# Row-max scores of an attention kernel dealt out head by head between the key scores, causal query tiles in reverse

## The edit

The two heads of a unit are issued apart. In step v the unit scores are: after key score 0 the second head of the unit before this step's pair (at v = 0 that of unit 15, which belongs to the group before), after key score 2 the first head of unit 2v, after key score 3 the second head of unit 2v and the first of unit 2v + 1. Before, unit 2v stood after key score 0 and unit 2v + 1 after key score 2. The causal units go from the last query tile (512 keys) to the first (128 keys). VectorE's program order is left as it was.

```diff
         def a_unit(k):
             y, r = (1, k) if k < 8 else (0, k - 8)
-            qt, pair = r // 2, r % 2
+            qt, pair = (r // 2 if y else QT - 1 - r // 2), r % 2
             return y, qt, pair, (SEQ if y else P * (qt + 1))
...
-            def score_unit(u, b, g, k):
+            def score_unit(u, b, g, k, heads=(0, 1)):
                 y, qt, pair, keys = a_unit(k)
-                pe.wait_ge(a_maxed, AMAX0 + 16 * u + k - 1)
+                if heads[0] == 0:
+                    pe.wait_ge(a_maxed, AMAX0 + 16 * u + k - 1)
                 slot = A_BANK + 2 * (k % 2)
-                for s in range(2):
+                for s in heads:
                     h = 2 * pair + s
...
-                mm.then_inc(a_scores, 1)
+                if heads[-1] == 1:
+                    mm.then_inc(a_scores, 1)
...
                         key_scores(b, g, v, 0)
-                        if not (last and g >= 2):
-                            score_unit(G * b + g + 2, ahead_b, ahead_g, 2 * v)
+                        if v == 0 and (g or not first) and not (last and g >= 3):
+                            score_unit(G * b + g + 1, b + (g + 1) // G, (g + 1) % G, 15, (1,))
+                        elif v and not (last and g >= 2):
+                            score_unit(G * b + g + 2, ahead_b, ahead_g, 2 * v - 1, (1,))
                         key_scores(b, g, v, 1)
...
                         key_scores(b, g, v, 2)
                         if not (last and g >= 2):
-                            score_unit(G * b + g + 2, ahead_b, ahead_g, 2 * v + 1)
+                            score_unit(G * b + g + 2, ahead_b, ahead_g, 2 * v, (0,))
                         key_scores(b, g, v, 3)
+                        if not (last and g >= 2):
+                            score_unit(G * b + g + 2, ahead_b, ahead_g, 2 * v, (1,))
+                            score_unit(G * b + g + 2, ahead_b, ahead_g, 2 * v + 1, (0,))
```

## The program it belongs to

```python
def _L0_xattn_ref(x, cross_input, ...):
    q = _heads(x @ Wq + bq); k = _heads(x @ Wk + bk); v = _heads(x @ Wv + bv)
    att = jnp.einsum('bhqd,bhkd->bhqk', q, k) * scale
    att = jnp.where(causal[None, None], att, -jnp.inf)
    y = jnp.einsum('bhqk,bhkd->bhqd', jax.nn.softmax(att, axis=-1), v)
    ...
    attc = jnp.einsum('bhqd,bhkd->bhqk', qc, kc) * scale
    y = y + jnp.einsum('bhqk,bhkd->bhqd', jax.nn.softmax(attc, axis=-1), vc)
    ...
    return y @ Wp + bp
...
x = x + jnp.tanh(g_xattn[0]) * _L0_xattn_ref(_layernorm(x, axis=-1), ctx_512, ...)
x = x + jnp.tanh(g_ffn[0]) * _L0_ffn_ref(_layernorm(x, axis=-1), ...)
```

## Baseline

| | |
|---|---|
| time, median of 3 runs | 825.69 us (823.3 to 829.02) |
| the profiled execution | 824.11 us, span 822.4 us |
| granted TensorE clock | 0.991 |
| PE busy | 773.2 us (94%) |
| VectorE busy | 436.8 us (53%) |
| ScalarE busy | 394.0 us (48%) |
| key scores L1207, 512 | 168.8 us, mean 344 ns |
| max scores L1192, 512, and mask L1195, 256 | 139.3 us and 51.2 us, mean 340 and 219 ns |
| products with the values L1221, 1024 | 115.9 us, mean 524 ns |
| exponentials L550, 512 | 252.1 us, mean 520 ns |
| maxima L726, 256 | 255.1 us, mean 1022 ns |

### Profiler output for the unedited kernel

One profiled execution on the slowest core, in us unless ns is written; L12 is line 12 of the kernel. 1 busy time (PEld: TensorE's weight loads), 2 busy tenths in 40 slices (PEclk: granted clock), 3 DMA queues, 4 the chain that ended last, 5 costly groups with the idle time before them and its releaser, 6 DMA issues.

```text
span 822.4 us, 12282 instructions
## 1 busy us (share of the span) xinstructions
PE 773.2 (94%) x4012; PEld 395.1 (48%) x4013; DVE 436.8 (53%) x653; ACT 394.0 (48%) x815; POOL 236.4 (29%) x277
## 2 busy tenths in 40 slices
PE   3998989999999999999999989998999999999993
PEld 1554533333443435343343446555656566656562
DVE  1669897777788676777866126632222222222220
ACT  1443257767767776777767951110232333333331
POOL 2785441211122121221113120473032323232322
PEclk9999999999999999999999999999899999999997
DMA  8486663433432234343220044584123232323221
GB/s 235 150 233 189 161 193 92 98 98 98 105 85 63 68 82 105 99 99 85 65 55 2 9 140 168 167 281 165 35 45 45 45 45 45 45 45 46 44 45 19
DMA packets 58031, 80.06 MB, mean 97 GB/s; under 512 B 8192, under 2 KB 44800, under 8 KB 57984
## 3 DMA queue, kind: packets, MB, share of 16 engines
q1 hardware_dynamic: 49408, 68.13, 29.9%
q0 software_dynamic: 7152, 9.34, 7.0%
q10 hardware_dynamic: 1424, 1.98, 1.0%
HBM read 49.86 MB, written 29.56 MB: 97 GB/s over the span
## 4 chain that ended last, share of the span: by engine, by line
PE 80%; DVE 7%; ACT 5%; issue 4%; DMA 2%; POOL 1%; SPq 0%; DVEq 0%; ACTq 0%; POOLq 0%
PE ps L1357 16%; PE ps L1221 12%; PE ps L1207 12%; PE ps L1371 8%; PE ps L1192 7%; PE ps L1380 7%; DVE maxes L726 4%; PE ps L1167 4%; ACT arena L550 3%; PE ps L1389 3%; PE ps L1364 2%; PE ps L1259 2%; PE ps L1235 1%; PE ps L1346 1%; PE ps L1195 1%
## 5 line engine op out<-in xcount | busy, mean ns | idle before, releaser
L550 ACT ACTIVATE arena<-ps 128x512 f32<-128x512 f32 (+3 forms) x512 | 252.1, 520 | 97.3 <-PE ps L1207 90.6
L726 DVE TENSOR_REDUCE maxes<-ps 128x2 f32<-128x1024 f32 (+3 forms) x256 | 255.1, 1022 | 73.6 <-PE ps L1195 59.2
L1207 PE MATMUL ps<-arena 98*128 98x512 bf16 (+3 forms) x512 | 168.8, 344 | 10.1 <-ACT arena L550 3.8
L1357 PE MATMUL ps<-arena 128*128 x312 | 147.5, 596 | 0.0
L1192 PE MATMUL ps<-arena 96*128 96x512 bf16 (+3 forms) x512 | 139.3, 340 | 3.9 <-DVE maxes L726 3.2
L1207 PEld LDWEIGHTS ps<-arena 98*128 98x128 bf16 x512 | 48.3, 97 | 153.8 <-ACT arena L550 129.5
L1221 PE MATMUL ps<-arena 128*32 128x512 f32 (+3 forms) x1024 | 115.9, 524 | 2.6 <-issue 1.2
L1101 POOL DMA_INDIRECT out<-arena x39 | 60.6, 1553 | 190.3 <-ACT arena L642 187.2
L887 DVE SCALAR_TENSOR_TENSOR arena<-arena,ps 128x512 f32<-128x512 f32 x39 | 26.8, 688 | 139.1 <-ACT arena L631 139.1
L1047 POOL TENSOR_SCALAR_AFFINE_SELECT arena<-arena 128x512 f32<-128x512 f32 x64 | 40.6, 635 | 156.2 <-ACT arena L550 156.2
L1357 PEld LDWEIGHTS ps<-arena 128*128 128x128 f32 x312 | 55.8, 191 | 41.9 <-issue 40.4
(11 more groups left out here) (139 smaller groups left out, 735.7 us busy)
## 6 DMA issues: line engine op xcount, KB each, us to landing
stacks<-arena SPq DMA_DIRECT2D x32, 384.0 KB, 2.6
arena<-stacks SPq DMA_DIRECT2D x64, 192.0 KB, 3.6
arena<-in_We SPq DMA_DIRECT2D x24, 512.0 KB, 8.5
arena<-stacks SPq DMA_DIRECT2D x64, 128.0 KB, 3.5
arena<-routed_rows SPq DMA_DIRECT2D x39, 129.0 KB, 2.1
arena<-stacks SPq DMA_DIRECT2D x64, 64.0 KB, 3.7
routed_rows<-pad SPq DMA_DIRECT2D x9, 387.0 KB, 4.6
xall<-in_x SPq DMA_DIRECT2D x4, 512.0 KB, 8.9
```

What stands on the lines that cost most here:

```text
L550: act.activation(prob[:, v % 4, h, q0:SEQ], ps[:, b_bank(b, g, h)[0], q0:SEQ], ACT.Exp, scale=SCALE).then_inc(exp_done, 1)
L726: dve.tensor_reduce(maxes[:, r, y, 2 * pair:2 * pair + 2, qt], ps[:, slot:slot + 2, 0:keys], AX, ALU.max).then_inc(a_maxed, 1)
L1207: pe.matmul(ps[:, bank, q0:SEQ], stk[0:STACKED, g, 2 * y + 1, h, P * j:P * j + P], stk[0:STACKED, g, 2 * y, h, q0:SEQ], start=True, stop=T ...
L1357: mm = pe.matmul(ps[:, 1 + 2 * m + r % 2], xT[:, r % 2, k], w13[:, e, m, k], start=k == 0, stop=k == KT - 1)
```

## Forecast, written ahead of the run

The prediction took a ring of latencies, no saturated engine, to pace the attention. Net 0.6 us a group over 14 groups, 8.4 us, less 1.5 at new sequences: 825.7 - 8.4 + 1.5 = 818.8; predicted 818 us, range 808 to 829.

## Measured

The kernel now needs 0.86% less time.

With the change the kernel takes 816.97 us (median of 15 runs, 814.35 to 820.18), the kernel before 823.94 us on the same chip (15 runs, 820.95 to 829.02). The ratio is 0.9914, with a 95% interval of 0.9897 to 0.9931: 7.1 us less, at most 8.5 and at least 5.7. Of the 15 executions after, eight had a granted TensorE clock of 0.993 or 0.994 and took 814.35 to 816.97 us, seven had 0.988 and took 819.04 to 820.18; between the lowest time before and the lowest after lie 6.6 us.

The account below looks back on a forecast made before the run.

Parts of the forecast that it names:

- A ring of two score banks sets the pace of the wide steps: Attention steps: no engine saturated; key score 1 needs key score 3's bank from the step before, after two exponentials.
- Wide steps keep their 1.73 us: Wide attention steps, key score 2 to next key score 1: span stays 1.73 us, gaining nothing or up to 0.1 us.
- Narrow steps gain 0.43 and 0.50 us by the reversal: Steps 6 into 7 and 7 into 0: spans fall from 1.68 and 1.55 us to 1.25 and 1.05, 0.9 in all.
- Wide units in step 4 cost 0.15 us: Step 4 of each attention group: wide units there add about 0.15 us, against the causal gain.
- Later maxima cost 0.15 us in steps 0 to 2: Steps 0 to 2 of a group: maxima that finish later add perhaps 0.15 us of waits.
- Each turn of a sequence loses 0.5 us to the later normalization: Three times, at a new sequence: later normalization delays the attention output's transposes, 0.5 us each, 1.5 us less gain.
- Nothing else changes outside the attention: Rest of the kernel, outside the attention: no change in time expected.
- The strongest way to be slower: Six steps of 14 groups: VectorE holds up odd units' first heads by 0.1 to 0.2 us net, giving 834 us.

## Looking back

### Why the prediction was right

The forecast was 818 us, the measurement is 817.0; the sum behind the forecast was 6.9 us less than before, and the measured ratio makes 7.1. Several of its terms were off, and they cancelled, so the closeness is in part luck.

The words used below: a group is eight steps, and "interval 3-4" is the time from the product with the values in step 3 to that in step 4. A plain group has no work of a sequence's end in it. At a turn, the first group of a new sequence (groups 4, 8 and 12), the attention output of the sequence before is transposed and projected too; groups 6 and 10 transpose its normalized rows. "The dealing" is the issuing of a unit's two heads apart, "the reversal" the causal query tiles from the last to the first.

The main cause of the gain is the two parts of the change together. With the reversal alone the kernel took 0.9965 of its time before, with the dealing alone 1.0008, with both 0.9914; in the traces, up to the last product with the values, that is -3.1, +0.7 and -6.5 us. A plain group fell from 23.06 us to 22.80, 22.70 and 22.01.

- **A ring of two score banks sets the pace of the wide steps, and no engine is saturated.** Right in part, and it is why the same matmuls in another order take less time. The ring allows from key score 2 to the next key score 1 one start-up delay and two exponentials. The delay is seen in the wide steps: key score 2 at 284.33 us, its exponential at 284.76, although the next matmul of TensorE starts 0.22 us after one of this width. The Trainium skill, "TensorE: Matmul & The Clock Gate", Part 2, gives a matmul's latency warm as (398 + N) / 2.4 ns, 379 ns for 512 columns, and says that in a row the drain of one matmul overlaps the fill of the next, about 216 ns from start to start for 512 columns; the traces agree, with rows of 0.38 or 0.39 us and starts 0.22 us apart. With one of the two heads of every cross-attention unit left out of the kernel before, the wide intervals 3-4 and 2-3 fell from 3.05 and 3.28 us to the ring's 2.88, and 1-2 did not move. So the ring is the floor, but only 1-2 had stood on it: 0-1, 2-3 and 3-4 lay 0.16, 0.39 and 0.17 us above it through TensorE's work or its order. Interval 2-3, where transposes stand, still takes 3.28 us after the change.
- **Wide steps keep their 1.73 us from key score 2 to the next key score 1, with nothing gained there or up to 0.1 us.** Mis-sized. I counted only how many heads lie between key score 2 and the next key score 1, and these are still four. But the third key score stood behind two of them, so the second exponential started 0.16 us late; of the 1.73 us I could explain 1.6, and this gap was the rest. Now key score 3 starts 0.45 us after key score 2, and the span is 1.57 us. With only that key score moved ahead of the unit, interval 3-4 fell from 3.05 to 2.88 us too. Interval 0-1 gained 0.16 us as well, but only with both parts: it stayed at 2.62 us with that key score moved alone, with the dealing alone and with the reversal alone. With the dealing alone a wide maximum was still running, and the first head of unit 1 started 0.41 us after the head before it instead of 0.22.
- **Narrow steps gain 0.43 and 0.50 us by the reversal.** Measured 0.31 or 0.32 and 0.53. The sum was nearly right, the cause was named by half: reversed alone, the step from 7 to 0 gained only 0.22, because both wide heads of the next group's first unit still stood between the first two key scores. Dealt out, the second head of the last unit stands there, and reversed it has 128 columns: 0.31 us more. This is the clearest place where each part needs the other. (The 1.68 us that I gave for step 6 into 7 ended at a weight load; from matmul to matmul it was 1.73, and it is 1.42 now.)
- **Wide units in step 4 cost 0.15 us.** Measured 0.12, with the dealing; without it, 0.26.
- **Later maxima cost 0.15 us in steps 0 to 2.** Not seen in a plain group: 2.46, 2.73 and 3.28 us are at or below the times before. There are short waits for maxima, 3.3 us over all attention steps in the list of waits, but they lengthen no interval of a plain group. Net a plain group gained 1.06 us where I had 0.6, that is 14.8 us and not 8.4 over 14 groups.
- **Each turn of a sequence loses 0.5 us to the later normalization,** which stands on VectorE behind a maximum that now begins later. This is the term that was furthest off. A turn rose from 25.84 to 26.65 us, where a plain group fell by 1.06: it falls 1.87 us short of the plain gain. Groups 6 and 10 fall 1.54 short of it, which I had not counted at all. Together that takes back 8.7 of the 14.8 us; the remaining 1.4 down to the 4.7 measured lie in groups 5, 9 and 13 and at the start of the attention. Of a turn's 1.87 us, the wait for the normalization is about 0.39: the transposes wait 0.38 us in the trace, and with the normalization moved ahead interval 3-4 fell by 0.39. TensorE's own transposes cost almost nothing before (3.09 and 2.87 us in intervals 3-4 and 4-5 of a turn, 3.05 and 2.85 in a plain group) and are on the path now: with three of four left out these two intervals fell by about 0.33 us each, the work removed. How the other 0.8 us come about was not tested. The two intervals are long for different reasons. Interval 3-4 is 3.88 us with the dealing in either causal order, and 3.40 with the reversal alone. Interval 4-5 follows the reversal, which puts the widest causal units into step 4, where transposes stand: 2.83 us with the dealing alone, 3.30 with the reversal alone, 3.42 with both.
- **Nothing else changes outside the attention.** Wrong by 1.8 us. Two groups have their units in the projections, and reversed they end with two narrow maxima of 0.75 us in all instead of two wide ones of 2.35, ahead of the last projection's work on VectorE. With the reversal alone this stretch took 80.46 us, with the dealing alone 82.27, as before.
- **The strongest way to be slower**, VectorE holding up the first head of every odd unit, did not come about: it would have shown in the wide intervals of plain groups, and they fell or stayed.

In sum: attention 4.7 us less where I had 6.9, projections 1.8 where I had none; together 6.5, and I had 6.9. The number was near for reasons that were only half right: a plain group's gain was put too low by 0.46 us, the loss in the groups with transposes too low by 7.2 us in all, and the projections were left out.

### What to carry to other kernels

Where a short ring of banks joins two engines, ask of every matmul not how many there are between two waits but which of them stands in front of the one that the other engine needs next; moving independent work behind it took 0.17 us off one interval of every plain group (3.05 to 2.88), though done alone it gave most of it back in others. Reorder so that wide filler work meets wide steps, and then look at the steps that have extra work of their own: of the 14.8 us that 1.06 us in each of 14 groups would have made, 8.7 were taken back in the five groups with extra transposes. Two changes of order that gave 0.4% and nothing alone gave 0.9% together, so a part that shows nothing by itself is not yet shown to be useless.

### What the runs showed of the hardware that was not expected

TensorE's clock fell to its lower level for a few microseconds within the attention, in the profiled execution of three of the kernels; in the others it stayed at the higher one there. In the kernel after with six transposes left out at each turn it was granted 1.00 up to 114 us, 0.66 from 114 to 116 and 0.50 or 0.52 up to 125, that is 1.2 instead of 2.4 GHz; between 110 and 114 us TensorE had been busy 2.68 of 4 us, at the passage from the projections to the attention. The run with half of the cross-attention heads left out had 0.52 from 116 to 123 us, at the same passage; in the traces before and after that passage ran at the higher level. Two tables by window (PE, PEld, DVE, ACT and POOL busy, then the granted clock):

```profile
110.00:114.00 4.00, 2.68 (x14) 1.66 (x13) 3.99 (x8) 1.22 (x4) 3.72 (x5) 1.00 0.52 181
114.00:116.00 2.00, 1.65 (x5) 0.68 (x6) 0.00 (x0) 1.76 (x4) 1.88 (x2) 0.66 0.90 283
...
116.00:121.00 5.00, 5.00 (x14) 1.38 (x11) 3.68 (x3) 3.11 (x7) 1.16 (x2) 0.50 0.99 228
121.00:125.00 4.00, 4.00 (x14) 0.88 (x14) 1.41 (x2) 1.74 (x4) 0.00 (x0) 0.52 1.03 270
```

One step interval there reads 4.52 us where it is 2.88 in the full change. The kernel with the normalization moved ahead had the same behind the small router matmuls of group 10, with TensorE recorded as busy all the time:

```profile
363.60:365.00 1.40, 1.40 (x15) 1.40 (x15) 0.49 (x1) 0.28 (x1) 0.63 (x1) 1.00 0.06 12
365.00:367.00 2.00, 2.00 (x13) 0.39 (x11) 0.96 (x1) 0.84 (x3) 0.00 (x0) 0.63 0.00 0
```

There one interval reads 4.16 us instead of 2.56, though the other kernels run the same router matmuls without it. Such an event costs 1.6 us or more, as much as many of the effects studied here, and it differs from one execution to the next of the same kernel: the 15 executions of the kernel after lie near 815 or near 820 us, with granted clocks of about 0.994 and 0.988. The step intervals of other groups, which repeat to 0.02 us, are what made the small terms readable.
